# A decoder layer: loading order of the weights, and which engine splits the query weights

**Trace summary.** How to read it: one execution, slowest core, us unless ns; L and a number is a source line. 1 busy time by engine, 2 the same in 40 slices (tenths; PEclk the granted TensorE clock), 3 DMA queues, 4 the chain that set the end, 5 groups by cost and what they waited for, 6 DMA issues and landing times.

```text
span 151.2 us, 2486 instructions; the slowest of 8 cores (148.7 to 151.2 us)
## 1 busy us (share of the span) xinstructions
PE 134.5 (89%) x833; PEld 90.1 (60%) x833; DVE 110.6 (73%) x216; ACT 85.8 (57%) x295; POOL 32.5 (21%) x32
## 2 busy tenths in 40 slices
PE   6399858999999999999999989959999998998950
PEld 2168626886353435445443458738898887987840
DVE  0275999845414775787579999999999955859851
ACT  3365451374584878868839534378477489650201
POOL 8003473630000500000000002745053122200101
PEclk9999995699999999999999999999999999999997
DMA  3999959999999999898771899989100000000002
GB/s 92 226 239 331 279 202 360 342 334 345 297 293 275 358 336 337 276 354 312 277 249 48 269 228 282 306 155 307 64 0 2 0 4 0 2 0 0 4 0 69
DMA packets 8940, 29.68 MB, mean 196 GB/s; under 512 B 1888, under 2 KB 3040, under 8 KB 6240
## 3 DMA queue, kind: packets, MB, share of 16 engines
q1 hardware_dynamic: 8784, 29.40, 62.0%
q10 hardware_dynamic: 144, 0.13, 0.3%
HBM read 29.26 MB, written 0.26 MB: 195 GB/s over the span
## 4 chain that ended last, share of the span: by engine, by line
PE 52%; DVE 21%; issue 10%; SPq 6%; DMA 6%; ACT 2%; POOLq 1%; POOL 0%; DVEq 0%; ACTq 0%
PE ps L907 13%; PE ps L1039 11%; DVE low L708 7%; DMA raw<-in_wqkv 6%; PE ps L952 5%; PE ps L1170 4%; SPq L277 4%; PE ps L926 4%; PE ps L1116 4%; PE ps L1025 3%; DVE high L703 3%; PE ps L1056 3%; PE ps L997 2%; DVE xprob L793 2%; PE ps L1147 2%
## 5 line engine op out<-in xcount | busy, mean ns | idle before, releaser
L334 POOL TENSOR_TENSOR small<-small 128x4 f32<-128x4 f32 (+1 forms) x12 | 16.9, 1409 | 97.2 <-DVE small L785 65.0
L1116 PE MATMUL ps<-high,x1T 128*128 128x512 f32 x64 | 23.4, 409 | 1.1 <-DVE low L708 0.7
L708 DVE TENSOR_TENSOR low<-raw,high 128x2048 fp32r<-128x2048 f32 x8 | 18.3, 2288 | 0.2
L926 PE MATMUL ps<-high,xs 128*128 128x512 f32 x40 | 16.1, 482 | 2.3 <-ACT high L400 2.3
L1039 PE MATMUL ps<-raw,vTx 128*64 128x512 f32 x64 | 17.0, 616 | 0.0
L453 ACT ACTIVATE prob<-ps,small 128x256 f32<-128x256 f32 x32 | 14.7, 482 | 1.4 <-DVE small L664 1.4
L1116 PEld LDWEIGHTS ps<-high,x1T 128*128 128x128 f32 x64 | 12.0, 188 | 3.8 <-issue 1.7
L671 DVE COPY probT<-ps 128x512 f32<-128x512 f32 x8 | 5.5, 690 | 11.8 <-PE ps L907 11.8
L1170 PE MATMUL ps<-vw,xprobT 128*128 128x256 f32 x96 | 13.2, 289 | 0.0
L400 ACT ACTIVATE vw<-ps 128x512 fp32r<-128x512 f32 x16 | 9.6, 608 | 6.2 <-PE ps L1039 6.2
L926 PE MATMUL ps<-low,xs 128*128 128x512 f32 x20 | 10.3, 513 | 3.0 <-DVE low L593 3.0
(11 more groups left out here) (141 smaller groups left out, 255.1 us busy)
## 6 DMA issues: line engine op xcount, KB each, us to landing
raw<-in_woT SPq DMA_DIRECT2D x8, 1024.0 KB, 13.9
raw<-in_wqT SPq DMA_DIRECT2D x8, 1024.0 KB, 7.2
raw<-in_wqkv SPq DMA_DIRECT2D x12, 256.0 KB, 7.9
raw<-in_wvT SPq DMA_DIRECT2D x2, 1024.0 KB, 13.1
raw<-in_wkT SPq DMA_DIRECT2D x2, 1024.0 KB, 18.3
raw<-in_wout SPq DMA_DIRECT2D x1, 1024.0 KB, 11.5
raw<-in_baseT SPq DMA_DIRECT2D x1, 1024.0 KB, 12.1
qkvbs<-in_qkvb SPq DMA_DIRECT2D x3, 256.0 KB, 7.7
```

The lines of the kernel that those rows point to most:

```text
L334: return nc.gpsimd.tensor_tensor(dst, src, cols(MHALF, n), ALU.pow)
L708: tt(low[s][:], raw[s][:], high[g % HI_SLOTS][:].bitcast(F32), ALU.subtract).then_inc(wq_lo, 1)
L926: last = mm(ps[:, t, :], xs[a][:, k, own], (high, low)[b][n][:, k], start=k == i == 0, stop=k == KC - 1 and i == 2)
L1116: last = mm(ps[:, g % 2, :], x1T[a][:, k], w[:, k], start=first and n == 0, stop=final and n == len(ks) * len(passes) - 1)
```

**Timings so far.**

| what | value |
|---|---|
| time, median of 3 runs | 153.02 us (152.85 to 153.06) |
| profiled execution, its own time | 153.06 us |
| its span in the profile | 151.2 us |
| TensorE busy, share of the span | 134.5 us, 89% |
| VectorE busy | 110.6 us, 73% |
| ScalarE busy | 85.8 us, 57% |
| GpSimd busy | 32.5 us, 21% |
| loaded from HBM | 29.26 MB |

**Reference program.**

```
x = layernorm(x + self_attention(x))            # 32 heads of 16, rope, causal, x is (4, 256, 512)
q = rmsnorm((x @ wq.T) by heads of 128)         # 32 heads, wq is (4096, 512)
k = rmsnorm((ctx @ wk.T) by heads of 128)       # 8 heads, 64 context rows
v = (ctx @ wv.T) by heads of 128
x = layernorm(x + softmax(q k / sqrt(128) + mask) v @ wo.T)    # wo is (512, 4096)
x = layernorm(x + top2_gated_lora_ffn(x))
```

**Patch.** The ring of slots is replaced by places named one by one. Output chunks get memory of their own, where the products with them are written later; the query chunks are loaded between them, and the residual and the bias come right ahead of query chunk 1. GpSimd, once it has rooted the keys and added the bias, makes both parts of query chunks 0 to 4; its first root of the queries comes behind them. VectorE splits chunks 5 to 7 and the base matrix, the low parts in halves of 128x1024. The turn of the keys moves from after the attention rounds into round 2, in another PSUM bank. The base matrix is loaded ahead of query chunks 5 to 7. The diff, cut to this:

```diff
...
-SLOTS, HI_SLOTS = 7, 3
+SLOTS, WIDE = 10, 184
 OUT_ROUNDS, XT_SLOTS = {3: 0, 4: 1, 5: 2}, 4
-QKV0, CV0, CK0, WO0, OUT0, WQ0, BASE0 = 0, 3, 5, 7, 15, 16, 24
+CV_SLOTS, CK_SLOTS, OUT_SLOT = (3, 4), (5, 6), 5
+WQ_SLOTS = ((0, 7), (1, 8), (2, 9), (3, 4), (10, 6), (0, 7), (1, 8), (2, 9))
+BASE_SLOTS = (5, 4)
+BY_POOL = 5
 POOL_CONSTS = 7
...
-        raw = [at(f"raw{s}", 8 * s, [P, KC, 512], F32) for s in range(SLOTS)]
-        low = [at(f"low{s}", 8 * s, [P, KC, 512], F32R) for s in range(SLOTS)]
-        high = [at(f"high{s}", 56 + 8 * s, [P, KC, 512], F32R) for s in range(HI_SLOTS)]
+        places = [8 * s for s in range(SLOTS)] + [WIDE]
+        raw = [at(f"raw{s}", kb, [P, KC, 512], F32) for s, kb in enumerate(places)]
+        part = [at(f"part{s}", kb, [P, KC, 512], F32R) for s, kb in enumerate(places)]
+        low, high = part[0:3], part[7:10]
+        wo = [at(f"wo{g}", 80 + 8 * g, [P, KC, 512], F32) for g in range(XG)]
...
-        WQ_BY_ACT = 2
-        BASE_HI, GATE_BANK = (XG - 1 - 2) % HI_SLOTS, 5
+        KEYS_ROUND, KEYS_BANK = 2, 1
+        GATE_BANK = 5
         X1_BANKS, X2_BANKS, BASE_BANKS, LOW_BANK = (3, 2), (0, 3), (2, 1), 4
-        def wq_high_done(g):
-            if g == WQ_BY_ACT:
-                return wq_hi_act, 1
-            return wq_hi, g + 1 - (g > WQ_BY_ACT)
+        def wq_low_done(g):
+            return (wq_lo, g + 1) if g < BY_POOL else (wq_lo_dve, 2 * (g - BY_POOL) + 1)
...
         def _(sp):
-            def load(n, src):
-                sp.dma_start(raw[n % SLOTS][:], src).then_inc(d_slot[n % SLOTS], 16)
+            def load(s, src, here):
+                sp.dma_start(raw[s][:], src).then_inc(here, 16)
+
+            def load_wo(g):
+                sp.dma_start(wo[g][:], woT[g]).then_inc(d_wo[g], 16)
+
+            def load_wq(g):
+                load(WQ_SLOTS[g][0], wqT[g], d_wq[g])
...
             def load_part(n, k):
-                sp.dma_start(raw[QKV0 + n][:, k], qkv_part(n)[:, k]).then_inc(d_part[n][k], 16)
+                sp.dma_start(raw[n][:, k], qkv_part(n)[:, k]).then_inc(d_part[n][k], 16)
...
             for n in range(2):
-                load(CV0 + n, wvT[n])
+                load(CV_SLOTS[n], wvT[n], d_cv[n])
             for n in range(2):
-                load(CK0 + n, wkT[n])
-
-            freed = [(qkv_mm, 2), (qkv_mm, 3), (qkv_mm, 5), (cv_mm, 1), (cv_mm, 1), (ck_mm, 1), (ck_mm, 1)]
-            freed += [(vw_mm, 2 * g + 2) for g in range(XG)] + [(o_mm, 1)] + [(q_mm, g + 1) for g in range(XG)]
-            for g in range(XG):
-                sp.wait_ge(*freed[WO0 + g - SLOTS])
-                load(WO0 + g, woT[g])
-                if g == 2:
-                    sp.wait_ge(stk_mm, FILLS)
-                    sp.dma_start(xres[:], x).then_inc(d_late, 16)
-                    sp.dma_start(outbs[:], outb.partition_broadcast(P)).then_inc(d_late, 16)
-            sp.wait_ge(*freed[OUT0 - SLOTS])
-            load(OUT0, wout.rearrange("(k p) n -> p k n", p=P))
-            for g in range(XG):
-                sp.wait_ge(*freed[WQ0 + g - SLOTS])
-                load(WQ0 + g, wqT[g])
+                load(CK_SLOTS[n], wkT[n], d_ck[n])
+
+            load_wo(0)
+            sp.wait_ge(qkv_mm, 2)
+            load_wq(0)
+            load_wo(1)
+            sp.wait_ge(s_lo, 4)
+            sp.dma_start(xres[:], x).then_inc(d_late, 16)
+            sp.dma_start(outbs[:], outb.partition_broadcast(P)).then_inc(d_late, 16)
+            sp.wait_ge(qkv_mm, 3)
+            load_wq(1)
+            sp.wait_ge(rope_done, 3)
+            load_wo(2)
+            sp.wait_ge(qkv_mm, 5)
+            load_wq(2)
+            sp.wait_ge(b_done, 5)
+            load_wo(3)
+            sp.wait_ge(cv_mm, 1)
+            load_wq(3)
+            sp.wait_ge(stk_mm, FILLS)
+            for g in (4, 5):
+                load_wo(g)
+            sp.wait_ge(ck_mm, 1)
+            load(OUT_SLOT, wout.rearrange("(k p) n -> p k n", p=P), d_wout)
+            load_wo(6)
+            sp.wait_ge(ck_tr, 1)
+            load_wo(7)
+            sp.wait_ge(s_mm, UNITS)
+            load_wq(4)
             sp.wait_ge(o_mm, 1)
+            load(BASE_SLOTS[0], baseT, d_base)
+            for g in range(BY_POOL, XG):
+                sp.wait_ge(q_mm, g + 1 - BY_POOL)
+                load_wq(g)
             for dst, src in ((gar[:, :, 0:NE], gateT), (gar[:, :, NE:], loraAT), (basebs[:], baseb.partition_broadcast(P)),
...
                 sp.dma_start(dst, src).then_inc(d_ffn, 16)
-            sp.wait_ge(*freed[BASE0 - SLOTS])
-            load(BASE0, baseT)
             sp.wait_ge(ln_out, 1)
...
+
+            def split_queries(g):
+                raw_slot, high_slot = WQ_SLOTS[g]
+                pool.wait_ge(d_wq[g], 16)
+                pool.wait_ge(*((qkv_mm, 2), (qkv_mm, 3), (qkv_mm, 5), (cv_mm, 1), (ck_mm, 1))[g])
+                nc.gpsimd.tensor_copy(part[high_slot][:], raw[raw_slot][:]).then_inc(wq_hi, 1)
+                pool.wait_ge(wq_hi, g + 1)
+                minus(part[raw_slot][:], raw[raw_slot][:], part[high_slot][:]).then_inc(wq_lo, 1)
+
...
             nc.gpsimd.tensor_tensor(xres[:], xres[:], outbs[:], ALU.add).then_inc(o_res, 1)
+            for g in range(BY_POOL):
+                split_queries(g)
...
                 for k in ks:
-                    part_here(act, QKV0 + n, k)
+                    part_here(act, n, k)
                     copy(high[n][:, k], raw[n][:, k]).then_inc(w_hi, 1)
...
                 nc.scalar.activation(kTx[:].rearrange("p a g k -> p g a k"),
-                                     ps[:, 4, :].rearrange("p (g a k) -> p g a k", g=4, a=2), ACT.Copy,
+                                     ps[:, KEYS_BANK, :].rearrange("p (g a k) -> p g a k", g=4, a=2), ACT.Copy,
                                      scale=cols(QK, 1)).then_inc(ck_done, 1)
...
             def att_columns(w):
+                if w == 0:
+                    act.wait_ge(o_res, 1)
                 act.wait_ge(att_tr, w + 1)
...
                     context_values_out()
+                if u == KEYS_ROUND:
+                    keys_out()
                 if u in TO_COLUMNS:
...
                     ctx_out(u // 2)
-            chunk_here(act, WQ0 + WQ_BY_ACT)
-            act.wait_ge(qkv_mm, 5)
-            copy(high[WQ_BY_ACT % HI_SLOTS][:], raw[(WQ0 + WQ_BY_ACT) % SLOTS][:]).then_inc(wq_hi_act, 1)
             att_columns(W8 - 1)
             vw_high(VW_AFTER[1])
-            keys_out()
             vw_high(VW_AFTER[2])
...
                 for k in ks:
-                    part_here(dve, QKV0 + n, k)
+                    part_here(dve, n, k)
                     dve.wait_ge(w_hi, KC * n + k + 1)
...
             def wq_high(g):
-                chunk_here(dve, WQ0 + g)
-                if g < HI_SLOTS:
-                    dve.wait_ge(qkv_mm, 5)
-                else:
-                    dve.wait_ge(q_mm, g - HI_SLOTS + 1)
-                nc.vector.tensor_copy(high[g % HI_SLOTS][:], raw[(WQ0 + g) % SLOTS][:]).then_inc(wq_hi, 1)
-
-            def wq_low(g):
-                s = (WQ0 + g) % SLOTS
-                dve.wait_ge(*wq_high_done(g))
-                tt(low[s][:], raw[s][:], high[g % HI_SLOTS][:].bitcast(F32), ALU.subtract).then_inc(wq_lo, 1)
+                raw_slot, high_slot = WQ_SLOTS[g]
+                dve.wait_ge(d_wq[g], 16)
+                nc.vector.tensor_copy(part[high_slot][:], raw[raw_slot][:]).then_inc(wq_hi_dve, 1)
+
+            def wq_low(g, half):
+                raw_slot, high_slot = WQ_SLOTS[g]
+                ks = slice(2 * half, 2 * half + 2)
+                dve.wait_ge(wq_hi_dve, g + 1 - BY_POOL)
+                tt(part[raw_slot][:, ks], raw[raw_slot][:, ks], part[high_slot][:, ks].bitcast(F32), ALU.subtract
+                   ).then_inc(wq_lo_dve, 1)
...
                     vw_low(p)
-                if u == UNITS - 2:
-                    wq_high(0)
-                if u == UNITS - 1:
-                    wq_low(0)
             att_rows(W8 - 1)
             vw_low(VW_AFTER[0])
-            wq_high(1)
             vw_low(VW_AFTER[1])
...
             vw_low(VW_AFTER[3])
-            wq_low(1)
             spread(0, cen1[:])
...
             nc.vector.tensor_scalar(cols(EPS_VE, 1), cols(LN1 + 8, 1), EPS, None, ALU.mult).then_inc(ln_eps, 1)
-            wq_low(2)
-
...
                     query_square(i - 1)
-                if HI_SLOTS <= i + 2 < XG:
-                    wq_high(i + 2)
-                    wq_low(i + 2)
+                if i == 2:
+                    wq_high(5)
+                if i == 3:
+                    wq_low(5, 0)
+                if i == 4:
+                    wq_high(6)
+                if i == 5:
+                    wq_low(6, 1)
+                if i == 6:
+                    wq_low(7, 0)
                 if i >= 2:
                     cross_norm(i - 2)
-                if i == HI_SLOTS:
+                if i == 3:
+                    wq_low(5, 1)
+                if i == 4:
+                    wq_low(6, 0)
```

(69 more changed lines are left out.)

**Effect.** The kernel now needs 2.8% more time.

The changed kernel takes 157.49 us (median), the kernel before 152.96 us beside it; the ratio is 1.0275, with a 95% interval of 1.024 to 1.0311. It is slower by 2.75%, where 150.0 us were forecast.

A forecast was written before the change was run, and what follows sets the result against it. TensorE's work was taken as unchanged, so only its waits for VectorE counted: 2.92 us, plus 0.3 us ahead of the stage, about 3.2 us, less 0.2 us for key work and remaining splits. Forecast 150.0 us, range 148.7 to 152.0.

The forecast's parts named there:

- GpSimd keeping up: Query splits on GpSimd: at most about 7.1 us a chunk, five from 51.2 us to about 87 us, 91 us with contention.
- waits for VectorE in the query stage: Query chunk stage, from 86 us: TensorE's waits are on the path, and a faster VectorE is worth their sum, 2.92 us.
- All three waits: TensorE in the query stage: 0.72 us for chunk 1's low part, 0.22 us for scores, 1.98 us for late-normalised probabilities.
- the attention ahead of it: Before the query stage: 0.3 us gained from splits, a copy and key turns moved; 0.2 us off for key work, remaining splits.
- The place called thin: Output weight loads between query chunks: output chunk 5 lands near 68 to 70 us, its round comes at about 72 us.
- the forecast's bad case: Output chunks late behind query chunks, or GpSimd at 11 us a chunk; TensorE waits some 4 us, 154.5 us; slower 0.10.
- the forecast's 3.4 us a megabyte: Weight loads: each megabyte takes 3.4 us at the roughly 310 GB/s of the middle slices.
- The way named to a slower kernel: Output loads late, or GpSimd sharing with VectorE at 11 us a chunk: TensorE waits some 4 us, 154.5 us; slower 0.10.

**Why the prediction was wrong.**

**The main cause of the slowdown: one long GpSimd instruction held up a short VectorE instruction on the critical path.** GpSimd began the 4.5 us subtraction of query chunk 4 about when VectorE came to the centring of the attention's output, two instructions of 0.35 us for which everything waits. On the slowest core the second took 4.62 us and ended 0.15 us behind GpSimd's subtraction. The step from the residual sum to the first query product grew from 2.63 us to 5.3 to 6.4 us on all cores. Then came a second price: TensorE had been idle for 3.8 us, its granted clock fell to 0.50, and its first 18 products took up to 6.85 us where 4.18 us are enough. (Seven cores show such a fall, after 3.4 to 3.9 us of idle time.) Together that is 5.1 to 6.4 us on seven cores, more than the gain, and 2.7 us on the one whose wait was shorter (2.48 us) and whose clock stayed at full there. The proof is one wait: with GpSimd held back from chunk 4 until the centring was done, the kernel took 152.1 to 152.4 us where the changed kernel takes 157.1 to 157.5 us, the centring took 0.62 us, and the clock stayed at full behind it. With the subtraction cut into four instructions of 128x512 and no wait, two executions took 151.3 and 152.6 us. With idle TensorE given useless products instead, the centring stayed slow, but the first chunk took 4.2 us on every core, so the 1.4 to 2.7 us behind the centring are the clock's. (That kernel itself took 159.1 to 159.7 us: on its slowest core the useless products came behind the wait and ran at the low clock.)

The Trainium skill, "SBUF — State Buffer", "Who interferes with whom", says that VectorE in a 2-port mode and GpSimd contend for one pair of ports, and that whoever issues first has it for the whole instruction while the other "fully blocks"; it counts copy, cast and `tensor_scalar` among the VectorE operations that can enter such a mode. This case agrees: the centring is a `tensor_scalar` with input and output in SBUF; it was held for 4.3 us by one long instruction, and with the subtraction cut in four each half took at most 1.43 us. VectorE's subtractions of 128x512 with one operand in PSUM took 0.68 us beside GpSimd's splits, as in the kernel before.

**The step that failed** is that on GpSimd keeping up. The forecast had five splits of at most 7.1 us follow each other from 51.2 us, be done at about 87 us, "at 91 us with contention", and the first root of the queries, wanted at about 91 us, "just fits" behind them. Contention was counted as a longer time for GpSimd, which had slack, and not asked of VectorE, which had none. The question left out was which VectorE instruction of the critical path falls into a 4.5 us instruction of GpSimd. The sizes were cautious: a chunk takes 6.45 us (1.90 and 4.55). That chunk 4 ended at 90.7 us, near the forecast, is luck: contention hardly slowed GpSimd (4.50 us for the subtraction of chunk 4), but it was done with chunk 3 at 76.7 us and then waited 7.55 us for the load of chunk 4 (6.1 to 8.4 us by core), which the forecast had at nothing. By an estimate from these times it would have ended chunk 4 at 83.2 us, ahead of the centring at 86.0 us, had the load been there; an earlier load was not run. The splits of chunks 0 to 3, at 51 to 77 us on the slowest core, did little harm: there VectorE's work comes from PSUM (the copy of 128x512 took 0.69 us with and without them).

**The gain was there, and its sum had the forecast size, in part by luck.** The forecast was that TensorE has 2.9 us of waits for VectorE in the query stage, and that VectorE relieved of its splits gives those back, with some tenths more: 3.2 us, 3.0 us net. With the collision taken away, and the waits for weights subtracted, attention and cross attention took 86.0 us where the kernel before took 89.2 us. All three waits (0.72, 0.22 and 1.98 us) are gone from the changed kernel's trace. But the query stage gave 3.7 us (1.0 us up to the first turn of queries, 2.7 us from there to the last), more than the sum of its waits, and the attention ahead of it, for which the forecast had 0.1 us of gain (0.3 less 0.2), got some 0.3 us longer (35.3 us from the first product with output weights to the residual sum, against 35.03 us). These two misses nearly cancel.

**The place called thin was thin.** The forecast was that output chunks come just in time, chunk 5 at 68 to 70 us for its use at 72 us. Measured, chunk 4 landed at 68.6 us, and TensorE waited for chunks 3 and 4 for 2.8 us on the slowest core, for 0 to 4.3 us by core. This was only in the forecast's bad case. In the kernel with GpSimd held back, cores without such waits needed 85.9 us for both attentions and one with 4.2 us of them 90.3 us: they cost the end their full length, and 1.5 us more on a core where the clock fell behind a wait of 1.87 us. By this sum they are why that kernel is about 1% and not 2% faster than the kernel before. At the forecast's 3.4 us a megabyte chunk 4 was due 2 to 4 us earlier. The rate doesn't explain it: 296 GB/s over the first 68.6 us are 20.3 MB, where all loads up to chunk 4 are 19.0 MB. So, by this estimate, some 1.3 MB of later loads had moved ahead of its end; the cause was not isolated.

**The way named to a slower kernel** was that output chunks land late, or that GpSimd needs 11 us a chunk because it shares with VectorE, and that TensorE then waits some 4 us (154.5 us; the forecast's own 150.0 us and 4 us make 154.0 us). Late output weights did come, and did cost up to 4.3 us. GpSimd and VectorE did meet, but GpSimd kept its 6.45 us a chunk and VectorE was the one held up.

**What to carry to other kernels.**

Work moved to GpSimd is not free when a critical VectorE instruction with input and output in SBUF meets a long GpSimd instruction: look along the critical path for copies, casts and scalar operations, start GpSimd behind them (one wait was worth 5 us here) or cut its instructions short (four pieces gave about as much in two executions). Each hold has a price too: with two splits held behind the centring, GpSimd came so late to its next work that TensorE waited 2.00 us for it and the gain was gone. Count a stall of TensorE by its length and by the slow products behind it. And when loads for a later stage are put between the loads of this one, take the time at which each chunk must be there from the trace, on every core, and for every engine that reads it: the slowest core sets the end, and with GpSimd held back it was the one that waited longest for weights (4.17 us).

**What the runs showed of the hardware.**

- VectorE's `tensor_scalar` of 128x256 within SBUF, 0.35 us alone, took up to 4.65 us in the changed kernel beside one GpSimd subtraction of 128x2048 (4.5 us), and at most 1.43 us beside subtractions of 128x512 (four of them took 5.06 to 5.10 us). GpSimd's own long subtraction was hardly longer for it (4.49 to 4.62 us in all cases).
- TensorE's granted clock fell to 0.50 after idle stretches of 3.4 to 3.9 us and stayed at 1.00 after ones of 2.48 and 3.15 us. But it was also at 0.50 behind a wait for weights of 1.87 us, at 0.58 behind one of 2.44 us, and in the kernel with the loads reordered at 0.57 behind a wait of 2.00 us, where TensorE had been busy for 1.00 us between 96 and 99 us. So the length of a wait alone doesn't tell. The Trainium skill, "TensorE: Matmul & The Clock Gate", Part 1, has the gate follow how busy TensorE has been of late, and these windows agree.
- Useless products kept the clock up where they lay in the idle time: 14 of them took 3.45 to 3.47 us on six cores where they did, and on one where they came behind a wait of 3.15 us, but 6.01 us behind a wait of 3.74 us.
- GpSimd copied 128x2048 in 1.89 us and subtracted 128x2048 in 4.5 us, against VectorE's 1.22 and 2.29 us.
